# Six edges per row instead of eight, a fifth row buffer or one more, and edge scatters that may run behind the ranking block

### What does this kernel compute?

```python
def _L1_gnn_ref(x, edge_index, W, b):            # the plain sum over neighbours
    ...
    h = jnp.einsum('nd,od->no', x, W)
    msg = h[src] * norm[:, None]
    out = jax.ops.segment_sum(msg, dst, num_segments=N) + b
    return jax.nn.relu(out)
...
# layer 0's feed-forward branch: attention over its own edge list gives the gates of the experts
    e = jax.nn.leaky_relu(a_src[src] + a_dst[dst], negative_slope=0.2)
    e_max = jax.ops.segment_max(e, dst, num_segments=M)
    ee = jnp.exp(e - e_max[dst])
    denom = jax.ops.segment_sum(ee, dst, num_segments=M)
    alpha = ee / (denom[dst] + 1e-16)
    msg = h[src] * alpha[:, :, None]
    agg = jax.ops.segment_sum(msg, dst, num_segments=M).reshape(M, HEADS * NUM_EXPERTS) + b_gat
...
    x = x + _L0_gnn_ref(...) + _L0_mix_ref(...)   # layers 1, 2 and 3 have the same two lines
    x = x + _L0_ffn_ref(...)
```

### What does the change do?

A row holds six edges instead of eight, so the main list has 159 row groups (954 gathers in a pass) and the second list 113 (678 gathers). The slots of the second list hold two values instead of four. The number of rows a target needs is computed by a multiplication, a rounding and a compare instead of a shift. The ranking block of the main list issues only the scatters of its first 70 groups of eight columns (560 of 784); the next 60 and 44 go out in the first two blocks of the second list's sort, and the other 120 at the beginning of its ranking block, which waits until all have landed. The second list's ranking block issues 224 of its 512 scatters; the last 288 are copied aside and go out from GpSimd in later blocks of layer 0, 51 of them between the gathers of the pass ae (one behind every third row group), the last ones in a block ahead of the pass that reads them. The passes ce, ee, ge and ae have one row buffer more than before (ce 5, ee 6, ge 6, ae 5 with the one that is lent by another tile). The step between sort and passes, which reads the slots back, handles more than 128 row groups in two halves.

```diff
-SLOTS = 8
+SLOTS = 6
...
+    return dict(G=G, J=J, wide=wide, room=room, starts=k.sb(f"{name}_starts", [128, T]), slots=kept("slots", (room + 128 * J, wide)),
...
+class Scatters:
+    def __init__(self, k, edge, name, late):
+        self.edge, self.J, self.next, self.late = edge, edge["J"], 0, late
+        self.cut = self.J - late
+        if late:
+            self.late_load, self.late_where = k.sb(f"{name}_late_load", [128, late, edge["wide"]]), k.sb(f"{name}_late_where", [128, late], I32)
+        self.landed = k.own_sem(f"{name}_landed")
+    def room(self, k):
+        self.load, self.where = k.sb("load", [128, self.J, self.edge["wide"]]), k.sb("where", [128, self.J], I32)
+    def keep_late(self, dve):
+        if self.late:
+            dve.drain()
+            dve.tensor_copy(self.late_load[:, :, :], self.load[:, self.cut:self.J, :])
+            dve.tensor_copy(self.late_where[:, :], self.where[:, self.cut:self.J])
+    def go(self, pool, n, late=False):
+        for c in range(self.next, min(self.next + n, self.J)):
+            where, of = (self.late_where[:, c - self.cut:c - self.cut + 1], self.late_load[:, c - self.cut, :]) if late else (self.where[:, c:c + 1], self.load[:, c, :])
+            pool.indirect_dma_start(self.edge["slots"], bass.IndirectOffsetOnAxis(ap=where, axis=0), of, None).then_inc(self.landed, 16)
+            self.next = c + 1
+    def go_late(self, n):
+        return lambda pool: self.go(pool, n, late=True)
+    def finish(self, pool, late=False):
+        self.go(pool, self.J, late)
+        pool.wait_ge(self.landed, 16 * self.J)
...
+                    if before is not None:
+                        before.go(pool, others[0])
...
+                    if before is not None:
+                        before.go(pool, others[1])
...
-                    dve.tensor_scalar(need[:, 0:NP], total[:, 0:NP], float(SLOTS - 1), None, ALU.add)
+                    dve.tensor_scalar(need[:, 0:NP], total[:, 0:NP], 1.0 / SLOTS, None, ALU.mult)
                     dve.drain()
                     dve.tensor_copy(need_i[:, 0:NP], need[:, 0:NP])
                     dve.drain()
-                    dve.tensor_scalar(need_i[:, 0:NP], need_i[:, 0:NP], 3, None, ALU.arith_shift_right)
-                    dve.drain()
                     dve.tensor_copy(need[:, 0:NP], need_i[:, 0:NP])
+                    dve.drain()
+                    dve.scalar_tensor_tensor(out=over[:, 0:NP], in0=need[:, 0:NP], scalar=-float(SLOTS), in1=total[:, 0:NP], op0=ALU.mult, op1=ALU.add)
+                    dve.drain()
+                    dve.tensor_scalar(over[:, 0:NP], over[:, 0:NP], 0.0, None, ALU.is_gt)
+                    dve.drain()
+                    dve.tensor_tensor(need[:, 0:NP], need[:, 0:NP], over[:, 0:NP], ALU.add)
...
+                    mine.keep_late(dve)
 
                 @block.gpsimd
                 def _(pool):
-                    for i in range(GROUPS):
+                    if before is not None:
+                        before.finish(pool)
+                    for i in range(groups):
                         pool.wait_ge(placed, i + 1)
                         pool.nop(nofuse=True)
-                        for u in range(STREAMS):
-                            c = i * STREAMS + u
-                            pool.indirect_dma_start(edge["slots"], bass.IndirectOffsetOnAxis(ap=where[:, c:c + 1], axis=0), load[:, c, :], None).then_inc(scattered, 16)
-                    pool.wait_ge(scattered, 16 * J)
+                        mine.go(pool, STREAMS)
 
 
 def row_tiles(k, edge, name):
...
+                    if between is not None:
+                        between(pool, g)
...
-    RING, HOTS, PARTS, EPS = 4, 6, 3, 1e-5
+    RING, HOTS, PARTS, EPS = 5, 6, 3, 1e-5
...
+def beside_pool(block, pool_work):
+    if pool_work is not None:
+        @block.gpsimd
+        def _(pool):
+            pool_work(pool)
...
+            def between(pool, g):
+                if g >= 4 and g % 3 == 0:
+                    late.go(pool, 1, late=True)
+            spare = X[:, 0:2 * SLOTS, :].rearrange("p (s a) f -> p s (a f)", s=SLOTS)
+            edge_pass(nc, edge, keys_values, "dot", 8, 32, 2 * D, Q_all, 32 ** -0.5, acc, const, "ae", ring=4, more=[spare], lent=X[0:8, 16:24, :].rearrange("p a f -> p (a f)"),
+                      lent_whole=flat(start.P2[0:8, :, :])[:, 0:BLOCK * NP], lent_top=X[:, 24, 0:128].rearrange("p (n h) -> p n h", h=8), between=between)
+            finish_heads(nc, acc, 8, 32, Q, "a_fin", eps=1e-8, send=start.take_back, pool_work=late.go_late(8))
         B = Q
         with Scope(nc, "a4") as j:
             XT = j.sb("XT", [128, 2, N])
-            turn_rows(nc, B, XT, const, "a_turn2")
-            project(nc, halves(XT), I["L0_gnn_Wo_w"], D, put_rows(B, add=A), "a_o", bias=I["L0_gnn_Wo_b"], send=start.wait_back)
-            tile_norm(nc, B, B, "a_n1", gain=I["L0_gnn_ln1_g"], shift=I["L0_gnn_ln1_b"])
-            turn_rows(nc, B, XT, const, "a_turn3")
-            experts(nc, XT, [(I["L0_gnn_ffn_w1"], I["L0_gnn_ffn_b1"]), (I["L0_gnn_ffn_w2"], I["L0_gnn_ffn_b2"])], 1, ACT.Gelu, B, "a_mlp")
-            tile_norm(nc, B, B, "a_n2", gain=I["L0_gnn_ln2_g"], shift=I["L0_gnn_ln2_b"], add_to=X)
+            turn_rows(nc, B, XT, const, "a_turn2", pool_work=late.go_late(6))
+            project(nc, halves(XT), I["L0_gnn_Wo_w"], D, put_rows(B, add=A), "a_o", bias=I["L0_gnn_Wo_b"], send=start.wait_back, pool_work=late.go_late(22))
+            tile_norm(nc, B, B, "a_n1", gain=I["L0_gnn_ln1_g"], shift=I["L0_gnn_ln1_b"], pool_work=late.go_late(20))
+            turn_rows(nc, B, XT, const, "a_turn3", pool_work=late.go_late(6))
+            experts(nc, XT, [(I["L0_gnn_ffn_w1"], I["L0_gnn_ffn_b1"]), (I["L0_gnn_ffn_w2"], I["L0_gnn_ffn_b2"])], 1, ACT.Gelu, B, "a_mlp", pool_work=late.go_late(72))
+            tile_norm(nc, B, B, "a_n2", gain=I["L0_gnn_ln2_g"], shift=I["L0_gnn_ln2_b"], add_to=X, pool_work=late.go_late(24))
...
-                tile_norm(nc, X, A, "b_norm")
-                turn_rows(nc, A, XT, const, "b_turn", send=inner.load)
+                tile_norm(nc, X, A, "b_norm", pool_work=late.go_late(12))
+                turn_rows(nc, A, XT, const, "b_turn", send=inner.load, pool_work=lambda pool: late.finish(pool, late=True))
...
-                edge_pass(nc, edge, table, "mix", 4, 64, 136, None, 0.2, acc, const, "ee", ring=5, tops=True, beside=mix)
+                edge_pass(nc, edge, table, "mix", 4, 64, 136, None, 0.2, acc, const, "ee", ring=6, tops=True, beside=mix)
...
-            edge_pass(nc, edge, table, "add", 8, 32, 264, s_all, 0.2, acc, const, "ge", ring=5, tops=True, send=load_own)
+            edge_pass(nc, edge, table, "add", 8, 32, 264, s_all, 0.2, acc, const, "ge", ring=6, tops=True, send=load_own)
...
-E_MAIN, J_MAIN, G_MAIN = 100000, 784, 125
-E_GAT, J_GAT, G_GAT = 65536, 512, 91
+E_MAIN, J_MAIN, G_MAIN = 100000, 784, 159
+E_GAT, J_GAT, G_GAT = 65536, 512, 113
+LATE = 288
...
+        with Scope(nc, "late") as held:
+            late = Scatters(held, gat, "gat", LATE)
+            with Scope(nc, "a") as j:
+                start = DenseStart(nc, j, I, X, const)
+                with Scope(nc, "sorts") as both:
+                    early = Scatters(both, main, "main", 0)
+                    with Scope(nc, "mains") as m:
+                        early.room(m)
+                        sort_edges(nc, main, I["src"], I["dst"], I["edge_attr_2"], E_MAIN, const, "em", start, early, inv_deg, send=start.load_x, groups=70)
+                        share = (F_ROOM + 256) // 128 // 3
+                        spans = [sorted_in[n * share * 128:(n + 1) * share * 128, :] for n in range(3)] + [sorted_out[F_ROOM:F_ROOM + 256, :]]
+                        with Scope(nc, "gats") as g:
+                            late.room(g)
+                            sort_edges(nc, gat, I["gat_src"], I["gat_dst"], None, E_GAT, const, "eg", DenseMix(start), late, clear=(share, spans, cleared), groups=28, others=(60, 44), before=early)
+                start.queries_room(j)
+                edge_rows(nc, main, const, "mr", send=start.load_queries, pool_work=late.go_late(24))
+                layer0_graph(nc, I, X, start, main, const, late)
+            layer0_experts(nc, I, X, gat, const, lower, late)
```

More of the change, by code:

```diff
@@ L103, in shares, with edge_list @@
     return [(to[0:WIDE], of[0:WIDE]), (to[WIDE:parts], of[WIDE:parts])]
-def edge_list(nc, k, name, G, J):
+def edge_list(nc, k, name, G, J, wide):
     def kept(n, shape):
@@ L113, in edge_list, with sort_edges @@
     room = G * NP * SLOTS
-    return dict(G=G, J=J, room=room, starts=k.sb(f"{name}_starts", [128, T]), slots=kept("slots", (room + 128 * J, 4)),
+    return dict(G=G, J=J, wide=wide, room=room, starts=k.sb(f"{name}_starts", [128, T]), slots=kept("slots", (room + 128 * J, wide)),
                 keys=kept("keys", (J, 128)), tiles=kept("tiles", (J, 128)), nodes=kept("nodes", (1, G * NP + 2)),
```

(87 more changed lines are left out.)

21 lines of the change are left out of this document (8 added, 13 removed).

### Where does the old version spend its time?

How to read it: one execution, slowest core, us unless ns; L and a number is a source line. 1 busy time by engine, 2 the same in 40 slices (tenths; PEclk the granted TensorE clock), 3 DMA queues, 4 the chain that set the end, 5 groups by cost and what they waited for, 6 DMA issues and landing times. The chain is left out here.

```text
span 11363.0 us, 113972 instructions
## 1 busy us (share of the span) xinstructions
PE 7439.6 (65%) x32472; PEld 5905.3 (52%) x32472; DVE 6038.7 (53%) x17050; ACT 2345.9 (21%) x5596; POOL 6028.1 (53%) x6164
## 2 busy tenths in 40 slices
PE   6873284177775588836777477788639657776637
PEld 4552164155554488735666335566527545555424
DVE  8994486288987322241222246777631245554466
ACT  0330010011111255410122021244212111111101
POOL 2777477577772177707777306777510147775000
PEclk9675555578877777868889688888769877777768
DMA  2331031366665111834333602222723234448000
GB/s 70 93 93 36 10 131 57 79 199 197 196 192 101 32 23 22 20 56 120 105 106 104 50 9 62 54 54 54 41 80 110 81 95 109 109 109 87 8 4 25
DMA packets 478953, 903.72 MB, mean 80 GB/s; under 512 B 173805, under 2 KB 290696, under 8 KB 477582
## 3 DMA queue, kind: packets, MB, share of 16 engines
q0 software_dynamic: 277568, 621.62, 27.5%
q1 hardware_dynamic: 200772, 274.87, 8.3%
HBM read 827.17 MB, written 68.88 MB: 79 GB/s over the span
## 5 line engine op out<-in xcount | busy, mean ns | idle before, releaser
L601 POOL DMA_INDIRECT ee_rows<-e_table,net_mr_data x1000 | 1007.8, 1008 | 773.9 <-POOLq L1757 459.2
L601 POOL DMA_INDIRECT ge_rows<-g_table,net_mr_data x1000 | 955.4, 955 | 489.6 <-issue 302.6
L935 POOL DMA_INDIRECT ce_rows<-c_table,net_mr_data x1000 | 946.9, 947 | 322.5 <-issue 212.6
L419 POOL DMA_INDIRECT main_slots<-em_load,em_where x784 | 815.7, 1040 | 455.6 <-issue 259.4
L601 POOL DMA_INDIRECT ae_rows<-a_table,net_mr_data x752 | 720.5, 958 | 304.6 <-issue 227.1
L601 POOL DMA_INDIRECT be_rows<-b_table,bx_br_data x728 | 692.9, 952 | 286.8 <-issue 220.4
L958 PE MATMUL ce_part_ps<-ce_rows,net_eye 125*125 125x256 f32 x2000 | 589.3, 460 | 359.7 <-DMA ce_rows<-c_table,net_mr_data 359.6
L958 PEld LDWEIGHTS ce_part_ps<-ce_rows,net_eye 125*125 125x125 f32 x2000 | 453.9, 233 | 493.3 <-DMA ce_rows<-c_table,net_mr_data 405.8
L419 POOL DMA_INDIRECT gat_slots<-eg_load,eg_where x512 | 519.8, 1015 | 306.2 <-issue 171.5
L649 PE MATMUL ge_to_act<-ge_rows,net_eye 125*125 125x256 f32 x2000 | 591.0, 461 | 10.4 <-ACT ge_part L725 7.0
L649 PE MATMUL ee_to_act<-ee_message,net_eye 125*125 125x256 f32 x2000 | 563.5, 445 | 49.1 <-DVE ee_part L806 47.4
(11 more groups left out here) (1006 smaller groups left out, 18208.7 us busy)
## 6 DMA issues: line engine op xcount, KB each, us to landing
em_key_row<-main_keys SPq DMA_DIRECT2D x98, 512.0 KB
f_w<-in_L_ffn_W_dram SPq DMA_DIRECT2D x40, 1024.0 KB, 5.1
eg_key_row<-gat_keys SPq DMA_DIRECT2D x64, 512.0 KB
ce_rows<-c_table,net_mr_data POOLq DMA_INDIRECT x1000, 2.8
ee_rows<-e_table,net_mr_data POOLq DMA_INDIRECT x1000, 2.6
ge_rows<-g_table,net_mr_data POOLq DMA_INDIRECT x1000, 2.8
main_slots<-em_load,em_where POOLq DMA_INDIRECT x784
b_own_rows<-bx_kept SPq DMA_DIRECT2D x100, 125.0 KB
```

Source lines behind the costliest of these rows:

```text
L419: pool.indirect_dma_start(edge["slots"], bass.IndirectOffsetOnAxis(ap=where[:, c:c + 1], axis=0), load[:, c, :], None).then_inc(scattered, 16)
L601: pool.indirect_dma_start(rows[n][:, s, :], None, table, bass.IndirectOffsetOnAxis(ap=data[:, g, s, 0:1].bitcast(I32), axis=0)).then_inc(g ...
L935: pool.indirect_dma_start(rows[:, g % RING, s, :], None, table, bass.IndirectOffsetOnAxis(ap=data[:, g, s, 0:1].bitcast(I32), axis=0)).the ...
```

### What were the times without the change?

| what | value |
|---|---|
| time, median of 3 runs | 11332.1 us (11329.84 to 11334.89) |
| span of the profiled execution, its own time by the trace | 11363.0 us |
| PE (TensorE matmul) busy | 7439.6 us (65%) |
| DVE (VectorE) busy | 6038.7 us (53%) |
| POOL (GpSimd) busy | 6028.1 us (53%), 6164 instructions |
| ACT (ScalarE) busy | 2345.9 us (21%) |
| mean granted TensorE clock | 0.761 of full speed |
| scatters of the main list, one DMA per 128 edges | 784, GpSimd busy 815.7 us |
| scatters of the second list | 512, busy 519.8 us |
| gathers of each pass over the main list | 1000, busy 946.9 to 1007.8 us in three of them |
| gathers of the pass over the second list | 728, busy 692.9 us |

### What did the forecast say?

GpSimd's scatters bound the sorts, gathers ge and the like, VectorE ae: 455 us net from moved scatters plus 180 from passes minus 100 in ae, 535 saved, about 10,800; stated 10,820 us, from 10,670 to 10,970.

### Faster or slower?

The edit saved 5.9% of the run time.

The changed kernel takes 10,665.4 us (median of 4 runs, 10,664.4 to 10,667.0) against 11,332.7 us: a ratio of 0.9411 (95% interval 0.9398 to 0.9425), 667 us less.

The account below looks back on a forecast made before the run.

Parts of the forecast that it names:

- ae becomes 100 us longer: Pass ae, VectorE-bound: slot-wide instructions shrink a quarter, the rest is paid per group; 159 groups at 9.2 us, plus 100 us.
- the further buffer for ce only: Pass ce: the gain of 70 us was forecast with its further row buffer.
- be, 20 us: Pass be: fewer gathers save only 20 us, as TensorE is close behind them.
- ee, 30 us: Pass ee: fewer gathers save half of what ge gains, 30 us.
- the 59 us forecast: Pass ge, set by its gathers: 954 instead of 1000 save 59 us.
- ce (71 of 70): Pass ce: a gain like that of ge, 70 us with its buffer.
- 532 were forecast: Both sorts: moved scatters let the main ranking end 307 us sooner and the second ranking 225 us sooner.
- not 307: Main list's ranking block: keeping 560 scatters, 767 us instead of 1075, it ends 307 us sooner.
- the 155 us of both together: Second sort's first two blocks, 155 us long, take 104 scatters of 142 us.
- forecast at 466 us: Second ranking block: 120 + 224 scatters take about 466 us instead of 691, 225 us sooner.
- The charges for late scatters (50 us) and for reading back (25 us): Layer 0 blocks too short for their late scatters cost 50 us; reading back more, shorter rows costs 25 us.
- The strongest case against the forecast: Per-group work binds ee, ce, ge, be, some 100 us each; late scatters exposed, 395 us: about 11,400 us; slower 0.02.

### Why was the prediction wrong: the buffer was left out of ae, and be and ee were held for less gather-bound than they were?

**The main cause of the 667 us** are two parts that nearly add up. With the scatters moved and rows of eight and the old buffers, the kernel took 10,976 us, 342 less than the kernel before; with rows of six and the further buffers and all scatters back in their own blocks it took 11,021 us, 298 less (one run each). The first part ends the two stretches, 310 and 244 us, in which GpSimd alone worked off scatters; the second cuts the indirect DMAs of a pass from 1000 to 954 (728 to 678 in be, the pass over the second list) and gives a buffer to ae, the first pass over the main list; ce, ee and ge are the later passes over it.

**Step that failed: ae becomes 100 us longer.** The prediction took VectorE's time per row group, let the three slot-wide instructions shrink by a quarter, and kept the waits per row group as they were: 159 groups at 9.2 us, 1460 us for the stretch from its first to its last gather. VectorE's work came out nearly as priced, 1230 us against 1218 (159 times 7.66). What failed is the idle time: by these terms it grows from 193 to some 245 us, and it fell to 122. From its first VectorE instruction to its end the pass got 20 us shorter, 1419.5 to 1399.8 us, because the waits were not a fixed share of a row group. VectorE's first instruction of a row group in ae, in the normal buffers (ae_rows) and in the one lent by X (net_X): count, busy us, mean ns, and after the bar the idle time before it with what ended it; first before the change,

```profile
L762 DVE TENSOR_TENSOR ae_rows<-ae_rows,ae_own_ps 125x2048 f32<-125x2048 f32 x94 | 214.4, 2281 | 62.5 <-DMA ae_rows<-a_table,net_mr_data 60.8 <-issue 0.2
...
L762 DVE TENSOR_TENSOR net_X<-net_X,ae_own_ps 125x2048 f32<-125x2048 f32 x31 | 70.9, 2288 | 71.1 <-DMA net_X<-a_table,net_mr_data 71.1
```

then after it,

```profile
L823 DVE TENSOR_TENSOR ae_rows<-ae_rows,ae_own_ps 125x1536 f32<-125x1536 f32 x128 | 223.4, 1745 | 35.3 <-DMA ae_rows<-a_table,net_mr_data 31.0 <-issue 0.5
...
L823 DVE TENSOR_TENSOR net_X<-net_X,ae_own_ps 125x1536 f32<-125x1536 f32 x31 | 54.1, 1745 | 4.8 <-DMA net_X<-a_table,net_mr_data 3.8
```

and with the change but the four buffers of before:

```profile
L823 DVE TENSOR_TENSOR ae_rows<-ae_rows,ae_own_ps 125x1536 f32<-125x1536 f32 x120 | 209.5, 1746 | 42.6 <-DMA ae_rows<-a_table,net_mr_data 39.1 <-issue 0.5
...
L823 DVE TENSOR_TENSOR net_X<-net_X,ae_own_ps 125x1536 f32<-125x1536 f32 x39 | 68.4, 1754 | 65.7 <-DMA net_X<-a_table,net_mr_data 65.7
```

VectorE waited 132 us for gathers before (60.8 + 71.1; 128 of it in the stretch from 2192 to 3562 us), 35 after, and 105 with six edges and four buffers. GpSimd in turn waited 173 us for a free buffer with four, and 79 with five. With four buffers ae took 1470.8 us, with five 1399.8: the buffer is worth 71 us. (The mean granted TensorE clock was 0.82 and 0.84 in the two; what this had of the 71 us was not separated.) The rows of six alone did make ae longer, as the prediction had it, but by 36 us (1435 to 1471 us, both with the scatters moved and four buffers), not by 100: VectorE's work grew by 59 us there, and its idle time did not grow with the row groups but fell by 23, from 229 to 206 us. The prediction named the further buffer for ce only, where the pass took 1248 us with it and 1247 without.

**Step that was sized too low: be, 20 us.** TensorE, busy 776 of the 914 us of be's gathers, was held to be close behind them as a limit. The gathers of be and of ee before the change (length, busy us of PE, PEld, DVE, ACT and POOL, granted TensorE clock, DMA share, GB/s):

```profile
3932.00:4846.00 914.00, 775.57 (x4621) 723.37 (x4622) 254.30 (x1119) 475.73 (x1108) 692.36 (x728) 0.79 0.41 21
...
6854.00:8176.00 1322.00, 1016.23 (x4089) 775.72 (x4090) 947.36 (x2226) 462.99 (x1116) 1007.23 (x1000) 0.84 0.34 54
```

TensorE did not bind: be fell by 101 us, and by 92 between the runs with rows of eight and of six, both with the scatters moved and the old buffers. The stretch of its gathers fell from 914 to 856 us, nearly in proportion to their number (728 to 678), with TensorE busy 774 us of it; VectorE waited 580 us for gathers in be before and still 377 after. The time from its last gather to its end fell from 107 to 64 us. By the code the 100 units of expert work are dealt out one to a row group, so that with 91 row groups the last few come behind the last one and with 113 none; that this is the cause of the shorter end was not tried.

**Likewise ee, 30 us.** The prediction expected half of the like gain in ee and gave no reason. VectorE was busy 947 us in 125 row groups before (7.6 us each) and 1016 us in 159 after (6.4 each), under the 7.8 us that six gathers took, and the gathers of ee took 1322 us before and 1245 after. With rows of six and the old buffers they took 1254 us, and the whole pass 1321 against 1322 with the further buffer, so the gain is that of the rows. ge (56 of the 59 us forecast) and ce (71 of 70) came out as priced, ce though by its fewer gathers and not by its buffer.

**The other way: the sorts gave 452 us, 532 were forecast.** The mechanism was right; two sizes were off. The ranking block of the main list handed over 289 us sooner and not 307, as its 560 scatters took 1.41 us each beside the ranking (209.7 to 996.9 us) and not 1.37. That average of before had in it the last 242 scatters, which came every 1.28 us when nothing else ran. And the 104 scatters in the second sort's first two blocks were compared with the 155 us of both together, though 60 of them stand in the first, which had 28 us of work. VectorE's first instruction in the second block, from the timeline after the change (start, us, and in brackets the idle time before it and what ended it):

```profile
1096.04 0.17 DVE L310 MEMSET eg_ones<- 25x128 f32 x1 [70.58 <-PEq L187]
```

and before:

```profile
1322.58 0.17 DVE L270 MEMSET eg_ones<- 25x128 f32 x1 [6.11 <-PEq L155]
```

VectorE waited 71 us there instead of 6, for the block of the 60 scatters to end; GpSimd then ran out of scatters in the second block and idled:

```profile
1198.86 1.48 POOL L141 DMA_INDIRECT main_slots<-mains_load,mains_where  x1 [41.11 <-POOLq L42]
```

With 16 and 88 scatters instead of 60 and 44 the first block fell from 90 to 31 us, the second grew from 116 to 143, and the kernel came to a ratio of 0.9381 against 0.9411. The second ranking, forecast at 466 us, took 468.

**The charges for late scatters (50 us) and for reading back (25 us) came to 88 us in the blocks behind ae.** With all scatters back in the sorts these blocks took 333 us instead of 408, and 321 before the change: 75 us are the late scatters' and 13 the reading back's. Half of the 88 is one place: the last 43 late scatters stand in a block that took some 15 us before, and the next one starts late.

```profile
3474.76 0.62 DVE L540 MEMSET bx_br_data<- 32x678 int32 x1 [51.39 <-PEq L1445]
```

VectorE waited 51 us there; before it waited 7. The 51 scatters between the gathers of ae cost 3 us (ae took 1396.6 us with all scatters back in the sorts, 1399.8 with these).

So ae was 120 us better than forecast, be 81 and ee 47; the sorts were 80 worse and the charges 13. The total is off by less than its parts, as the misses of the sorts hid some of those of the passes. The strongest case against the forecast, per-group work binding in ee, ce, ge and be and late scatters fully exposed, did not come about: all four passes got shorter, and the 288 late scatters cost some 75 us behind ae and not 395. The 11,400 us put on that case do not follow from its terms either: four passes 100 us longer and 345 us more for the scatters than charged make some 11,550 us or more.

### What carries over to other kernels?

When a loop's work per step changes together with the number of its buffers, don't carry its waits over per step: price the busy work of each engine, and read from the trace who waited for whom. In ae both sides waited with four buffers, VectorE 105 us for gathers and GpSimd 173 us for a free buffer, and a fifth gave 71 us. In ge, with five, VectorE waited 412 us and GpSimd 21, and a sixth gave the pass nothing. When work is moved behind a barrier, compare it with each block that takes it, not with their sum. Where a pass is paced by the issue of indirect DMAs, count DMAs: here the gathers of ge fell from 1285 to 1229 us as their number fell from 1000 to 954, although there were 27% more row groups.

### What did the runs show of the hardware that was not expected?

An indirect DMA cost GpSimd the same with short and with long rows: gathers of be (20 floats a row) and of ae (512 floats a row), durations in ns.

```profile
L660 POOL DMA_INDIRECT be_rows<-b_table,bx_br_data x678: 940/945/1895, 3548.2 to 4403.6; - x170
```

and

```profile
L660 POOL DMA_INDIRECT ae_rows<-a_table,net_mr_data x768: 941/947/1834, 1740.1 to 3084.2; - x192
```

The medians are 945 and 947 ns for 80 and 2048 bytes a row. The Trainium skill, Perfetto Trace Analysis, section "DMA Instruction — SWDGE (GPSIMD)", says that the profiled end of such a DMA is the writing of its last descriptor, not the end of the data movement. The trace agrees, as the gathers of before that last some 0.95 us (all passes but ce) took a median of 3.6 us from issue to landing.

The same scatters came every 1.41 us beside the ranking on VectorE (543 in 765 us, before) and every 1.28 us in the stretch behind it, in which nothing else ran (242 in 310 us). What makes the difference was not tried.
